# The second layer's depthwise convolution summed in PSUM, one channel tile after the other

## The chip, the cores and the metric

The kernel runs on one core of a Trainium2 chip. The metric is device time in microseconds (us) of one execution, as the median of several. The core has TensorE (PE in the profile; its weight loads are PEld), VectorE (DVE), ScalarE (ACT), GpSimd (POOL) and SyncE (SP, which here only issues DMAs). SBUF is the working memory. PSUM, into which TensorE writes, has room for 4096 fp32 values in each of 128 partitions; GpSimd does not touch it.

## The reference

Sixteen images of 256 channels and 32 x 32 positions go through two layers, all in fp32.

The first layer (group norm, softmax attention with four heads, projection, residual) is not touched by the change. The second layer, shortened:

```python
pos = conv_general_dilated(x, conv_w, padding=1, feature_group_count=256)   # depthwise 3 x 3
x = x + pos + conv_b                          # shortcut
q, k, v = split(windows(x) @ wqkv.T + bqkv)   # windows of 15 x 15, eight heads of 32
q, k = softplus(l2_normalize(q)), softplus(l2_normalize(k))
kv   = einsum('bhnd,bhne->bhde', k, v) * SCALE
ksum = sum(k) + EPS
out  = einsum('bhnd,bhde,bhn->bhne', q, kv, 1 / einsum('bhnd,bhd->bhn', q, ksum))
x = unwindow(out) + x
x = x + ((x @ wfc1.T + bfc1) @ wfc2.T + bfc2)
```

## The kernel before, in words

An image is held with channels in the partitions: two channel tiles `t` of 128 x 1024. The two layers run one after the other; the first takes some two thirds of the time, and its output goes through device memory (`layer_out`). What follows is the second layer, `layer1`.

**The shape of the work.** Every product of TensorE that has to be as exact as fp32 is made from an upper and a lower part of each factor: ScalarE rounds a tile to its upper part (`x1_u`, `x2_u`), GpSimd subtracts it to get the lower part (`x1_l`, `x2_l`), and TensorE adds three products. Each engine has its own program, an order written out by hand in a function `image(b, p, sl, ...)`; engines meet only at semaphores. A `wait_ge` holds back everything behind it on its engine. Nothing is planned by a scheduler, so the order of the lines in `image` is the order of the work. Images 0, 1, 14 and 15 are written out; a loop runs over the rest, two at a time.

**One image, b.** TensorE goes through `PRODUCTS1`: five `kv` products (keys and values of two window tiles each, the last of one) with `q 0` and `q 1` between them, `norm` (sums of the squares of q by head), `den` and `num` (the attention of the image before, b - 1), `state` 0 and 1 (the tables of this image), `mlp` 0 and 1 of image b - 1, and `state 2`. A product goes to the next of four slots in PSUM in turn (`SLOTS1 = 4`, each of two banks, so the four fill PSUM); before it is written, `pe.wait_ge(to.free, ...)` waits until the product that had the slot before has been read. Kv products are read by VectorE (`add_bias`), q, norm and den by ScalarE (`q_parts`, `q_ln_norm`, `reciprocal`), num, state and mlp by VectorE (`weighted`, `tables`, `finish`).

**The convolution runs one image ahead.** ScalarE's `prepare(b + 1, t)` copies the image into a frame of zeros (`y_pad`, L1203) and writes the centre tap, the residual and the bias into `x1` in SBUF (L1206). VectorE adds the eight other taps, each `x1 = y_pad shifted * tap + x1` over 128 x 1024 (L1359). `convolve(b + 1, taps)` does each tap for tile 0 and then for tile 1, so that a tap's predecessor in its own tile is one instruction back. In the order of VectorE: tap 0 behind `add_bias 0`, taps 1 and 2 behind `add_bias 1`, tap 3 behind `add_bias 2`, tap 4 behind `add_bias 4`, and taps 5 to 7 (six instructions) behind `weighted`, before `tables`. When the eighth tap of a tile is done, ScalarE's `upper_x1` puts the image into window order (L1215, five copies) and rounds it (L1220); GpSimd's `lower_x1` (L1567) makes the lower part, and the next image's products may start.

**ScalarE's order in an image:** `prepare` for both tiles, `q_parts` 0 and 1 (L1229, L1232), `k_square` (L1263), `q_ln_norm 0` (L1241), `reciprocal 0` (L1283, L1286), `q_ln_norm 1`, `k_rnorm` (L1267, L1269), `q_rnorm 0` (L1248), `reciprocal 1`, `k_softplus` (L1273, L1275), `upper_x2` for both (L1290), `q_softplus 0`, `q_rnorm 1`, `upper_x1` for both, `q_softplus 1`, `reorder` for both (L1299).

**GpSimd's order:** `clamp_q` 0 and 1 (L1551), `normalise_q 0` (L1557), `add_attention` for both (L1563, with `x1w` of the image before), `lower_x2` for both (L1572), `normalise_q 1` (L1557), `lower_x1` for both (L1567). The MLP products wait for `lower_x2`.

**VectorE's others:** `k_norms` (L1393, L1396), `split_v` (L1384), `k_normalise` (L1401 to L1410; `k_softplus` waits for it), `weighted` (L1444; GpSimd's `add_attention` waits for it), `tables` (L1430, L1432), `finish` (L1451).

**SyncE** loads image b + 2 into `y_in` once `centred` says that L1206 has read the one before, and then stores the output of image b - 1.

Of the kernel before, what the change touches and what calls it, by code (L numbers as in the profile page):

```python
# [71 lines left out]
def needed(count):  # L72


    return not isinstance(count, int) or count > 0
# [817 lines left out]
EDGES = WINDOWS[WHOLE][0]  # L893

TILES = [(w, WINDOWS[w][0] + i * 113, 113 - i) for w in range(WHOLE) for i in range(2)] + [(None, EDGES, sum(CUT))]
SLOTS1 = 4


def orders(image, windows):
# [29 lines left out]
def layer1(nc, y, vectors, taps, wqkvT, kv_bias, fc1, fc2T, out):  # L929
# [19 lines left out]
    with ExitStack() as ctx:  # L949
# [39 lines left out]
        def flat(tile, width):  # L989
# [6 lines left out]

        slots = [(ctx.enter_context(nc.psum_tensor(f"slot1_{i}", [P, 2 * HALF], F32)),
                  sem(f"slot1_full{i}"), sem(f"slot1_free{i}")) for i in range(SLOTS1)]
        early = [tile for tile, _, _ in slots]
        tail_slots = Slots(slots, [name for name in PRODUCTS1 if name[0] in OF_LAST], U0 + (B - 1) * U)  # L1000
        (vectors_in, centre_made, framed, w_in, c_step, consts, w_split, mlp_made, w_ready, y_loaded, padded,
# [193 lines left out]

        @block.scalar
        def _(act):
            def prepare(b, t):

                act.wait_ge(y_loaded, DMA * (b + 1))  # L1200
                if needed(8 * b):
                    act.wait_ge(tapped[t], 8 * b)
                nc.scalar.copy(y_pad[:, t, 1:SIDE + 1, 1:SIDE + 1], image_view(y_in[:, t, :])).then_inc(padded, 1)  # L1203
                if needed(ORDERS * (CT * (b - 1) + t + 1)):
                    act.wait_ge(ordered, ORDERS * (CT * (b - 1) + t + 1))
                nc.scalar.activation(x1[:, t, :], y_in[:, t, :], ACT.Identity, scale=centre[:, t:t + 1],  # L1206
                                     bias=conv_b[:, t:t + 1]).then_inc(centred, 1)

            def upper_x1(b, p, sl, t):
# [93 lines left out]
            act.wait_ge(centre_made, 1)  # L1303
            act.wait_ge(framed, 1)
            for t in range(CT):
                prepare(0, t)
            for t in range(CT):
                upper_x1(0, 0, None, t)
            act.wait_ge(consts, 1)

            def image(b, p, sl, first=False, last=False):
                if not last:
                    prepare(b + 1, 0)
                    prepare(b + 1, 1)
                q_parts(sl, b, 0)
                q_parts(sl, b, 1)
                k_square(sl, b)
                q_ln_norm(sl, b, 0)
                if not first:
                    reciprocal(sl, b, 0)  # L1320
                q_ln_norm(sl, b, 1)
                k_rnorm(b)
                q_rnorm(b, 0)
                if not first:
                    reciprocal(sl, b, 1)
                k_softplus(b)
                if not first:
                    upper_x2(b, 0)
                    upper_x2(b, 1)
                q_softplus(sl, b, 0, first)  # L1330
                q_rnorm(b, 1)
                if not last:
                    upper_x1(b + 1, 1 - p, sl, 0)
                    upper_x1(b + 1, 1 - p, sl, 1)
                q_softplus(sl, b, 1, first)
                if not first:
                    reorder(sl, b, 0)
                    reorder(sl, b, 1)
# [7 lines left out]

        @block.vector
        def _(dve):
            def convolve(b, taps_):

                around = [(dy, dx) for dy in range(3) for dx in range(3) if (dy, dx) != (1, 1)]
                for n in taps_:
                    dy, dx = around[n]
                    for t in range(CT):
                        if n == 0:
                            dve.wait_ge(centred, CT * b + t + 1)
                        else:
                            dve.wait_ge(tapped[t], 8 * b + n)
                        nc.vector.scalar_tensor_tensor(  # L1359
                            out=image_view(x1[:, t, :]), in0=y_pad[:, t, dy:dy + SIDE, dx:dx + SIDE],  # L1360
                            scalar=tap[:, t, 3 * dy + dx:3 * dy + dx + 1], in1=image_view(x1[:, t, :]), op0=ALU.mult,
                            op1=ALU.add).then_inc(tapped[t], 1)

            def add_bias(sl, b, u):

# [87 lines left out]

            dve.wait_ge(vectors_in, 2 * DMA)
            nc.vector.tensor_scalar(centre[:], tap[:, :, 4], 1.0, None, ALU.add).then_inc(centre_made, 1)
            convolve(0, range(4))

            dve.wait_ge(w_in, 6 * DMA)
            nc.vector.tensor_copy(w_u[:], w_f).then_inc(w_split, 1)
            dve.wait_ge(w_split, 1)  # L1460
            nc.vector.tensor_tensor(w_l[:], w_f, w_u[:].bitcast(F32), ALU.subtract).then_inc(w_split, 1)
            convolve(0, range(4, 8))
            dve.wait_ge(mlp_made, 1)
            for m in range(CT):
                nc.vector.tensor_copy(m_u[:, m, :], early[m][:, 0:C]).then_inc(w_split, 1)
# [8 lines left out]
            def image(b, p, sl, first=False, last=False):  # L1474
                add_bias(sl, b, 0)
                if not last:
                    convolve(b + 1, (0,))
                add_bias(sl, b, 1)
                if not last:
                    convolve(b + 1, (1, 2))  # L1480
                add_bias(sl, b, 2)
                if not last:
                    convolve(b + 1, (3,))
                add_bias(sl, b, 3)
                add_bias(sl, b, 4)
                if not last:
                    convolve(b + 1, (4,))
                k_norms(b)
                split_v(sl, b)
                k_normalise(b)  # L1490
                if not first:
                    weighted(sl, b, 0)
                    weighted(sl, b, 1)
                if not last:
                    convolve(b + 1, (5, 6, 7))
                tables(sl, b, 0)
                tables(sl, b, 1)
                if not first:
# [140 lines left out]
```

## Time and profile before

| | us |
|---|---|
| median of three runs | 3075.09 |
| lowest and highest | 3068.26, 3076.15 |
| the profiled execution's own time | 3069.54 |
| its span, first to last instruction | 3067.80 |
| PE busy | 2683.1 (87%) |
| PEld busy | 2124.3 (69%) |
| DVE busy | 1989.1 (65%) |
| POOL busy | 1943.3 (63%) |
| ACT busy | 1938.1 (63%) |

The profile is of one execution on the chip. Busy times are of the whole span, so they mix the two layers; the second begins at about 2080 us. A group of instructions is written as line, engine, operation, output and inputs by name, their sizes, and how many there were. In a timeline, neighbouring instructions of one kind are merged: `x6` with a duration is that of the six together. Square brackets behind a row give how long its engine had been idle before it, and what it was waiting for. Lines are those of the kernel before. The granted clock of TensorE (PEclk) is a share of 2.4 GHz: 0.50 is 1.2 GHz.

### The profile page before, as it was taken

Reading aid. Unit: us, or ns where it says so; the run is one execution under the profiler, and the core shown is the slowest. Engines: PE = TensorE matmul, PEld = TensorE weight load, DVE = VectorE, ACT = ScalarE, POOL = GpSimd, SP = SyncE. Lnnn points to the kernel's source line nnn. Section 1 sums busy time; section 2 is a strip of 40 time slices with the busy share of each in tenths; the row PEclk is TensorE's granted clock in tenths of the full one; section 3 lists DMA queues with packets and bytes.
Section 4 is the critical chain, followed back from the end, with each engine's and each line's share of the span. In section 5 each row is a group of like instructions: output and inputs, shape, how many; then the busy total and the mean of one; then the engine's idle time right before and its main releaser. Section 6 shows DMA issues by size and latency. Waiting matters only on the chain. (4 is left out here: it accounts for less than half of the span.)

```text
span 3067.8 us, 36826 instructions
## 1 busy us (share of the span) xinstructions
PE 2683.1 (87%) x12136; PEld 2124.3 (69%) x12136; DVE 1989.1 (65%) x2013; ACT 1938.1 (63%) x2104; POOL 1943.3 (63%) x810
## 2 busy tenths in 40 slices
PE   4899999999999999999999999985788888788787
PEld 3677777777777777777777777763677667667666
DVE  3565555646556465564655555536988999989983
ACT  3666666676666666666666666663656666666664
POOL 2677767676676776767777767673535544644643
PEclk8999999999999999999999999997889899999999
DMA  3133222322233222422233222302010010010000
GB/s 96 42 80 93 72 58 77 94 68 75 55 92 92 56 75 57 113 69 62 68 73 98 68 62 71 81 26 97 14 55 28 27 55 27 27 55 27 27 28 28
DMA packets 56128, 189.35 MB, mean 62 GB/s; under 512 B 8083, under 2 KB 10390, under 8 KB 56086
## 3 DMA queue, kind: packets, MB, share of 16 engines
q1 hardware_dynamic: 56086, 188.80, 22.7%
q8 instruction: 25, 0.41, 0.1%
q14 instruction: 17, 0.14, 0.0%
HBM read 54.55 MB, written 33.55 MB: 29 GB/s over the span
## 5 line engine op out<-in xcount | busy, mean ns | idle before, releaser
L812 POOL TENSOR_TENSOR p_l<-p_f,p_u 128x1024 fp32r<-128x1024 f32 x512 | 1222.6, 2401 | 567.2 <-ACT p_u L531 565.0
L526 ACT ACTIVATE p_f<-slot 128x1024 f32<-128x1024 f32 x512 | 524.7, 1025 | 472.3 <-PE slot L379 469.1
L646 DVE TENSOR_REDUCE neg_max<-slot 128x1 f32<-128x1024 f32 x512 | 598.0, 1214 | 132.3 <-PE slot L352 131.6
L531 ACT CAST p_u<-p_f 128x1024 fp32r<-128x1024 f32 x512 | 537.6, 1050 | 16.2
L1359 DVE SCALAR_TENSOR_TENSOR x<-y_pad,tap,x 128x1024 f32<-128x1024 f32 x256 | 448.7, 1806 | 7.3 <-ACT x L1206 7.1
L352 PE MATMUL slot<-key,qry 128*128 128x512 f32 x1024 | 316.3, 411 | 84.0 <-DVE yt L679 27.0
L398 PE MATMUL av<-p_l,v_on 128*128 128x512 f32 x1024 | 331.3, 405 | 43.6 <-POOL p_l L812 42.6
L377 PE MATMUL slot<-qry,key 128*128 128x512 f32 x1024 | 327.7, 401 | 14.8 <-DVEq L717 11.0
L1551 POOL TENSOR_SCALAR q_w<-q_w 128x1024 f32<-128x1024 f32 x32 | 88.7, 2773 | 394.0 <-ACT q_w L1241 394.0
L393 PE MATMUL av<-p_u,v_on 128*128 128x512 f32 x1024 | 332.5, 406 | 5.2 <-DVE o_n L664 5.2
L395 PE MATMUL av<-p_u,v_lo 128*128 128x512 f32 x1024 | 327.5, 401 | 0.0
L379 PE MATMUL slot<-qry,key 128*128 128x512 f32 x1024 | 322.0, 395 | 0.0
L352 PEld LDWEIGHTS slot<-key,qry 128*128 128x128 f32 x1024 | 183.5, 190 | 176.1 <-ACT p_f L526 39.0
L398 PEld LDWEIGHTS av<-p_l,v_on 128*128 128x128 f32 x1024 | 190.5, 191 | 110.1 <-POOL p_l L812 67.6
L377 PEld LDWEIGHTS slot<-qry,key 128*128 128x128 f32 x1024 | 191.3, 191 | 62.4 <-DVEq L717 11.5
L395 PEld LDWEIGHTS av<-p_u,v_lo 128*128 128x128 f32 x1024 | 195.6, 191 | 46.2
L379 PEld LDWEIGHTS slot<-qry,key 128*128 128x128 f32 x1024 | 194.5, 190 | 46.5
L393 PEld LDWEIGHTS av<-p_u,v_on 128*128 128x128 f32 x1024 | 184.1, 190 | 54.3 <-issue 9.2
L664 DVE COPY o_n<-av 64x1024 f32<-64x1024 f32 x64 | 77.9, 1217 | 159.0 <-PE av L398 158.6
L504 ACT ACTIVATE qk_u<-slot,vecs 128x1024 fp32r<-128x1024 f32 x64 | 71.4, 1116 | 170.4 <-PE slot L304 170.4
L638 DVE TENSOR_TENSOR v_lo<-slot,v_on 128x1024 fp32r<-128x1024 f32 x32 | 39.2, 1224 | 198.5 <-ACT v_on L514 198.5
L1073 PE MATMUL slot<-w_u,x_u 128*113 128x512 f32 (+2 forms) x288 | 123.2, 428 | 46.6 <-POOL x_l L1567 46.6
(171 smaller groups left out, 5075.7 us busy)
## 6 DMA issues: line engine op xcount, KB each, us to landing
qry<-qk_u SPq DMA_DIRECT2D x128, 256.0 KB, 4.8
key<-qk_u SPq DMA_DIRECT2D x128, 256.0 KB, 4.7
xt<-in_x SPq DMA_DIRECT2D x16, 1024.0 KB, 7.1
yt<-in_x SPq DMA_DIRECT2D x16, 1024.0 KB, 4.8
key<-qk_l SPq DMA_DIRECT2D x64, 256.0 KB, 5.0
qry<-qk_l SPq DMA_DIRECT2D x64, 256.0 KB, 4.6
layer_out<-yt SPq DMA_DIRECT2D x16, 1024.0 KB, 4.8
y_in<-layer_out SPq DMA_DIRECT2D x16, 1024.0 KB, 4.8
```

The costliest lines, as they stand in the source:

```text
L352: mm = nc.tensor.matmul(out[:, n], qry1[:, h % HEADS0, i * P:(i + 1) * P], key1[:, h % HEADS0, n], start=True, stop=True)
L377: nc.tensor.matmul(out[:, n], key1[:, h, jj], qry1[:, h, n], start=True, stop=False)
L379: mm = nc.tensor.matmul(out[:, n], key2[:, s, jj], qry2[:, s, n], start=False, stop=True)
L393: nc.tensor.matmul(av[:, n], upper, p_u[:, r, n], start=(j == 0), stop=False)
L395: nc.tensor.matmul(av[:, n], lower, p_u[:, r, n], start=False, stop=False)
L398: mm = nc.tensor.matmul(av[:, n], upper, p_l[:, r, n], start=False, stop=(j == JT - 1))
L526: nc.scalar.activation(p_f[:, g % WHOLE_RING, :], src[:], ACT.Exp, scale=SCALE).then_inc(it.free, 1)
L531: nc.scalar.copy(p_u[:, g % RING, :], p_f[:, g % WHOLE_RING, :]).then_inc(p_u_ready, 1)
L646: nc.vector.tensor_reduce(neg_max[:, i:i + 1], src[:], AX.X, ALU.max, negate=True).then_inc(it.free, 1)
L812: nc.gpsimd.tensor_tensor(p_l[:, g % RING, :], p_f[:, g % WHOLE_RING, :], p_u[:, g % RING, :].bitcast(F32), ALU.subtract).then_inc(p_l_rea ...
L1073: mm = nc.tensor.matmul(o, l, r, start=(n == 0), stop=(n == len(terms) - 1))
L1359: nc.vector.scalar_tensor_tensor(out=image_view(x1[:, t, :]), in0=y_pad[:, t, dy:dy + SIDE, dx:dx + SIDE], scalar=tap[:, t, 3 * dy + dx:3 ...
```

## The change

One product slot is given up, and its two banks become one tile, `conv`. The centre tap is written by ScalarE into `conv` instead of `x1`; taps 0 to 6 read and write `conv`; tap 7 reads `conv` and writes `x1` in SBUF, from where the rest goes on as before. As there is one `conv` for both channel tiles, tile 1 begins when all eight taps of tile 0 are done, and the taps of a tile follow each other directly. ScalarE's `prepare` is split into `pad` and `begin_conv`; `begin_conv` of tile 1 now stands behind `k_square`. On VectorE the taps are placed anew: two of tile 0 behind each of `add_bias` 0, 1, 2 and 4, two of tile 1 behind `split_v`, and six of tile 1 behind `weighted`. The wait for `ordered`, that `x1` has been read, moves from ScalarE to tap 7.

```diff
-SLOTS1 = 4
+SLOTS1 = 3
...
+        conv = ctx.enter_context(nc.psum_tensor("conv", [P, 2 * HALF], F32))
...
-            def prepare(b, t):
+            def pad(b, t):
                 act.wait_ge(y_loaded, DMA * (b + 1))
                 if needed(8 * b):
                     act.wait_ge(tapped[t], 8 * b)
                 nc.scalar.copy(y_pad[:, t, 1:SIDE + 1, 1:SIDE + 1], image_view(y_in[:, t, :])).then_inc(padded, 1)
-                if needed(ORDERS * (CT * (b - 1) + t + 1)):
-                    act.wait_ge(ordered, ORDERS * (CT * (b - 1) + t + 1))
-                nc.scalar.activation(x1[:, t, :], y_in[:, t, :], ACT.Identity, scale=centre[:, t:t + 1],
+            def begin_conv(b, t):
+                earlier = 8 * b if t == 0 else 8 * (b + 1)
+                if needed(earlier):
+                    act.wait_ge(tapped[1 - t], earlier)
+                act.wait_ge(padded, CT * (b + 1))
+                nc.scalar.activation(conv[:], y_in[:, t, :], ACT.Identity, scale=centre[:, t:t + 1],
                                      bias=conv_b[:, t:t + 1]).then_inc(centred, 1)
...
             for t in range(CT):
-                prepare(0, t)
+                pad(0, t)
+            for t in range(CT):
+                begin_conv(0, t)
...
             def image(b, p, sl, first=False, last=False):
                 if not last:
-                    prepare(b + 1, 0)
-                    prepare(b + 1, 1)
+                    pad(b + 1, 0)
+                    pad(b + 1, 1)
+                    begin_conv(b + 1, 0)
                 q_parts(sl, b, 0)
                 q_parts(sl, b, 1)
                 k_square(sl, b)
+                if not last:
+                    begin_conv(b + 1, 1)
                 q_ln_norm(sl, b, 0)
...
-            def convolve(b, taps_):
+            def convolve(b, t, taps_):
                 for n in taps_:
                     dy, dx = around[n]
-                    for t in range(CT):
-                        if n == 0:
-                            dve.wait_ge(centred, CT * b + t + 1)
-                        else:
-                            dve.wait_ge(tapped[t], 8 * b + n)
-                        nc.vector.scalar_tensor_tensor(
-                            out=image_view(x1[:, t, :]), in0=y_pad[:, t, dy:dy + SIDE, dx:dx + SIDE],
-                            scalar=tap[:, t, 3 * dy + dx:3 * dy + dx + 1], in1=image_view(x1[:, t, :]), op0=ALU.mult,
-                            op1=ALU.add).then_inc(tapped[t], 1)
+                    if n == 0:
+                        dve.wait_ge(centred, CT * b + t + 1)
+                    else:
+                        dve.wait_ge(tapped[t], 8 * b + n)
+                    if n == 7 and needed(ORDERS * (CT * (b - 1) + t + 1)):
+                        dve.wait_ge(ordered, ORDERS * (CT * (b - 1) + t + 1))
+                    to = x1[:, t, :] if n == 7 else conv[:]
+                    nc.vector.scalar_tensor_tensor(
+                        out=image_view(to), in0=y_pad[:, t, dy:dy + SIDE, dx:dx + SIDE],
+                        scalar=tap[:, t, 3 * dy + dx:3 * dy + dx + 1], in1=image_view(conv[:]), op0=ALU.mult,
+                        op1=ALU.add).then_inc(tapped[t], 1)
...
-            convolve(0, range(4))
+            convolve(0, 0, range(8))
...
-            convolve(0, range(4, 8))
+            convolve(0, 1, range(8))
...
                 add_bias(sl, b, 0)
-                    convolve(b + 1, (0,))
+                    convolve(b + 1, 0, (0, 1))
                 add_bias(sl, b, 1)
-                    convolve(b + 1, (1, 2))
+                    convolve(b + 1, 0, (2, 3))
                 add_bias(sl, b, 2)
-                    convolve(b + 1, (3,))
+                    convolve(b + 1, 0, (4, 5))
                 add_bias(sl, b, 3)
                 add_bias(sl, b, 4)
-                    convolve(b + 1, (4,))
+                    convolve(b + 1, 0, (6, 7))
                 k_norms(b)
                 split_v(sl, b)
+                    convolve(b + 1, 1, (0, 1))
                 k_normalise(b)
...
                     weighted(sl, b, 0)
                     weighted(sl, b, 1)
-                    convolve(b + 1, (5, 6, 7))
+                    convolve(b + 1, 1, range(2, 8))
                 tables(sl, b, 0)
```

## Rows read from the trace of the kernel before

**Rows 1.** The waits from 2150 us on: engine, line, waited for: us in total, times, longest us.

```profile
ACT x1wb L1215 <- DVE x L1359: 49.4, 9, 6.9
...
PE slot L1073 <- POOL x_l L1572: 71.1, 16, 8.4
```

**Rows 2.** GpSimd's timeline: start us, us, engine line op out<-in xcount [idle before <-releaser].

```profile
2219.29 4.82 POOL L1567 TENSOR_TENSOR x_l<-x1wa,x_u 128x1024 fp32r<-128x1024 f32 x2 [3.75 <-ACT x_u L1220]
...
2977.23 4.82 POOL L1567 TENSOR_TENSOR x_l<-x1wb,x_u 128x1024 fp32r<-128x1024 f32 x2 [3.78 <-ACT x_u L1220]
```

**Rows 3.** ScalarE's timeline in one image.

```profile
2404.46 1.24 ACT L1206 ACTIVATE x<-y_in,vecs,centre 128x1024 f32<-128x1024 f32 x1
...
2424.29 1.10 ACT L1241 ACTIVATE q_w<-slot,tiny 128x1024 f32<-128x1024 f32 x1
...
2425.74 1.02 ACT L1283 ACTIVATE x<-slot 128x1024 f32<-128x1024 f32 x1 [0.36 <-PE slot L1158]
...
2429.34 0.35 ACT L1269 ACTIVATE krn<-kln,unlift 128x72 f32<-128x72 f32 x1
...
2452.40 1.47 ACT L1215 COPY x1wa<-x 128x450 f32<-128x450 f32 x5 [6.86 <-DVE x L1359]
```

**Rows 4.** VectorE's timeline in the same image.

```profile
2421.96 2.47 DVE L1359 SCALAR_TENSOR_TENSOR x<-y_pad,tap,x 128x1024 f32<-128x1024 f32 x2
...
2429.73 0.44 DVE L1401 TENSOR_TENSOR knw<-krn,ksq 128x72 f32<-128x72 f32 x1 [1.11 <-ACT krn L1269]
...
2430.70 0.23 DVE L1407 TENSOR_TENSOR knw<-knw,krn 128x72 f32<-128x72 f32 x1
...
2430.97 2.56 DVE L1410 TENSOR_TENSOR k_w<-k_in,knw 128x2304 f32<-128x2304 f32 x1
...
2435.66 1.22 DVE L1444 TENSOR_TENSOR x<-slot,x 128x1024 f32<-128x1024 f32 x1 [0.68 <-PE slot L1158]
...
2436.81 16.76 DVE L1359 SCALAR_TENSOR_TENSOR x<-y_pad,tap,x 128x1024 f32<-128x1024 f32 x6
```

**Rows 5.** GpSimd's timeline in the same image.

```profile
2431.78 3.98 POOL L1557 TENSOR_TENSOR q_w<-q_f,q_w 128x1024 f32<-128x1024 f32 x1
...
2435.71 5.67 POOL L1563 TENSOR_TENSOR x<-x1wa,x 128x1024 f32<-128x1024 f32 x2
...
2441.35 6.63 POOL L1572 TENSOR_TENSOR x_l<-x,x_u 128x1024 fp32r<-128x1024 f32 x2
...
2447.94 3.35 POOL L1557 TENSOR_TENSOR q_w<-q_f,q_w 128x1024 f32<-128x1024 f32 x1
```

**Rows 6.** GpSimd's timeline in the last image, which has no taps.

```profile
3014.82 4.66 POOL L1563 TENSOR_TENSOR x<-x1wa,x 128x1024 f32<-128x1024 f32 x2
...
3019.45 4.67 POOL L1572 TENSOR_TENSOR x_l<-x,x_u 128x1024 fp32r<-128x1024 f32 x2
```

**Rows 7.** The timeline of all engines, GpSimd and VectorE side by side.

```profile
2398.99 2.36 POOL L1567 TENSOR_TENSOR x_l<-x1wb,x_u 128x1024 fp32r<-128x1024 f32 x1
...
2399.15 2.48 DVE L1451 SCALAR_TENSOR_TENSOR x<-slot,mlp_bias,x 128x1024 f32<-128x1024 f32 x2 [0.16 <-DVE ks L1432]
```

**Rows 8.** Two lines by source: xcount: duration ns min/median/max, first and last start, forms.

```profile
L1359 DVE SCALAR_TENSOR_TENSOR x<-y_pad,tap,x x256: 1265/1276/3408, 2088.6 to 2974.5; 128x1024 f32<-128x1024 f32 x128
...
L1451 DVE SCALAR_TENSOR_TENSOR x<-slot,mlp_bias,x x32: 1272/1284/1285, 2221.8 to 3060.6; 128x1024 f32<-128x1024 f32 x32
```

**Rows 9.** TensorE by stretches: from:to us, busy of PE (and PEld), PEclk, DMA share, GB/s.

```profile
2401.40:2421.10 19.70, 19.62 (x78) 14.90 (x78) 0.92 0.28 106
...
2448.00:2455.21 7.21, 7.18 (x24) 5.58 (x24) 0.76 0.00 0
...
2459.90:2478.30 18.40, 18.33 (x78) 13.93 (x78) 1.00 0.30 114
...
3024.00:3029.90 5.90, 5.72 (x25) 1.00 0.00 0
...
3029.90:3031.70 1.80, 1.71 (x15) 1.00 0.00 0
```

More of the change, by code:

```diff
@@ L1486, in image @@
                 if not last:
-                    convolve(b + 1, (4,))
+                    convolve(b + 1, 0, (6, 7))
                 k_norms(b)
                 split_v(sl, b)
+                if not last:
+                    convolve(b + 1, 1, (0, 1))
                 k_normalise(b)
```

## The prediction

> **What bounds the kernel now.** I read the waits of the second layer first, then the POOL timeline for the period of one image, then one image engine by engine. The first layer (up to about 2080 us) is untouched by the diff and is left out.
>
> The waits show two things at the end of every image: ScalarE waits up to 6.9 us for a tap of VectorE (L1359) before it can reorder the next image, and TensorE waits for GpSimd (L1572) before the MLP products [rows 1]. From one start of `lower_x1` (L1567) to the one 13 images later (the first and the last of 14 such rows) it is 2977.23 - 2219.29 = 757.94 us, so an image takes 58.30 us [rows 2]. There are 14 such periods, those of images 1 to 14; image 0 and the last are of another make.
>
> In the image whose products start at 2401.48 us, the taps between `weighted` and `tables` take 16.76 us for six [rows 4], 2.79 each, while the floor of one is 1.265 to 1.276 us and its longest 3.408 [rows 8]. In the same stretch GpSimd takes 6.63 us for the two of L1572 and 3.35 for L1557 [rows 5]; in the last image, which has no taps, the two of L1572 take 4.67, 2.33 each [rows 6]. 1.0 of the 3.3 us of one GpSimd instruction is therefore waiting for VectorE, and 2.1 of the 3.4 us of one tap is waiting for GpSimd: they take turns. A VectorE instruction of the same kind with one tensor in PSUM (L1451) does not do this: two of them ran in 2.48 us beside a GpSimd subtraction that kept its 2.36 [rows 7], and over all 32 it spread only from 1272 to 1285 ns [rows 8]. A tap that adds to PSUM has one SBUF input, as L1451 has, and I count it as free of the turns.
>
> **The change, step by step,** in the times of that image, from one profiled execution. A tap alone is 1.276 us. Two now alternate between channel tiles and start 1.19 apart (2.47 for two, less 1.28) [rows 4]; in sequence each waits for the one before. Dependent instructions start 0.04 after the end of the last (L1407 takes 0.23, L1410 starts 0.27 after it [rows 4]), so a chained tap costs 1.31, 0.12 more.
>
> Tap with its sum in PSUM: no row has VectorE writing PSUM. The nearest is L1451, PSUM in, 1.284 us against 1.276 [rows 8]. From below L1359's minimum 1.265; from above its longest, 3.408, if the turns remained. I take 1.28.
>
> The Trainium skill, "VectorE: DVE Perf Modes", section on the TRN2 errata, charges a VectorE instruction 120 cycles with a PSUM source against 58 from SBUF, at 0.96 GHz an estimated 65 ns more per tap, against this change. By that page four taps on the path would add 0.26 us an image, an estimated 4 us in all. The rows of this trace differ: 8 ns [rows 8].
>
> *Up to the last kv product.* Four runs of one to four taps become three pairs (2.50 us each), inside the waits for products. The pads and the first `begin_conv` stand where ScalarE waits anyway. Nothing.
>
> *Taps 6 and 7, then `begin_conv` of tile 1.* The pair starts at 2421.96, so tap 7 starts at 2423.27 and ends at 2424.55. ScalarE reaches `begin_conv(b+1, 1)` behind `k_square`, where it waits for tap 7, and everything queued behind it (`q_ln_norm`, `reciprocal`, `k_rnorm`) waits too. The instruction is the old L1206, 1.24 us, next start 1.14 later [rows 3]. So L1241 moves from 2424.29 [rows 3] to 2424.59 + 1.14 = 2425.73: +1.44 on the path. ScalarE idled 0.36 before L1283 [rows 3] and that is used up, so from the second L1241 on the shift is +1.01 (L1283 at 2425.73 + 1.02 = 2426.75 against 2425.74): `krn` starts at 2430.35, and GpSimd's L1557 may start at 2431.78 + 1.01 = 2432.79.
>
> *Two taps before `k_normalise`.* They start where VectorE idled 1.11 us (from 2428.62 [rows 4], 0.05 later now) and take 2.50, so L1401 starts at about 2431.1 instead of 2429.73, and L1410 at 2432.33 instead of 2430.97: +1.36.
>
> *The turn that stays.* L1410 has two SBUF inputs and L1557 still meets it: 3.98 us [rows 5] for about 2.37. L1410 holds first, by 2432.79 - 2432.33 = 0.46 us (0.81 now). L1557 then ends as now, 4.74 after L1410's start (2435.71 - 2430.97): 2437.07.
>
> *GpSimd without turns.* The two of L1563 take 4.66 instead of 5.67, the two of L1572 4.67 instead of 6.63 [rows 5, 6]: 2437.07 + 4.66 + 4.67 = 2446.40, and the MLP may start at 2446.44, against 2448.00. L1557 of tile 1 takes 2.39 and ends at 2448.8 instead of 2451.3.
>
> *Last six taps.* VectorE's L1444 shifts from 2435.66 to 2436.26 (it then follows its twin, not TensorE), so the taps start at 2437.41 and end 5 x 1.31 + 1.28 = 7.83 later, at 2445.24 instead of 2453.57. ScalarE is free for `upper_x1` at 2452.40 - 6.86 = 2445.54 [rows 3], now about 0.3 later for the delays above, 2445.85; so it waits for no tap. Its four pieces take 4.94, until 2450.8; both L1567 (2.4 each) follow L1557: 2448.8 + 4.8 = 2453.6.
>
> *What is late next: TensorE itself.* It runs MLP and the third state before the next kv: 2446.44 + 5.87 at full clock (24 matmuls in 5.9 us at 1.00 [rows 9]) or 7.2 with the granted clock at 0.76 [rows 9], then about 0.1 and 1.6 to 1.8 for the state [rows 9]. The next image's products start between 2454.0 and 2455.6, at or behind the 2453.6 of GpSimd.
>
> *The clock.* The 78 matmuls of kv and q took 19.70 us at a mean granted clock of 0.92 and 18.40 at 1.00 (2.4 GHz); TensorE had idled about 2.6 us ahead of each [rows 9]. With MLP, state and kv back to back nothing is idle ahead of kv, and I count 18.40, 1.3 less than in the walk; the state and the MLP, with idle time ahead of them still, I leave between their two durations.
>
> *Three slots.* `kv 2` waits for `kv 0` and so on, each freed several us earlier. The nearest are `den 0` (needs q 1 freed by ScalarE's L1232) and `mlp 1`, which now waits for `tables 0`: free at about 2447.1, needed at 2449.4. `kv 0` waits for `finish 0`, about 2450.9. No cost while the taps are short; without that cover `mlp 1` is first.
>
> *Sum.* A period is 2454.0 - 2401.48 = 52.5 to 54.1, less 1.3: 51.2 to 52.8, and 52.0 in the middle. 14 x (52.0 - 58.3) = -88 us. Once: eight chained taps per tile at the start and `begin_conv(0, 1)` waiting between (+0.5), and image 0, where no GpSimd stretch is freed to pay for the delays (+0.4). SP's load of `y_in` is released about 18 us later in the image (`centred` of tile 1), with the store queued behind it not due before the next image and the pads needing it 30 us on: nothing. Total -87 us: the profiled execution's 3069.54 (span 3067.80) becomes 2982.5; it lies 5.6 below the median of the three runs, 3075.09, and against that median it is 2988.
>
> **Rivals.**
>
> *The turn flips.* If L1557 starts before L1410, VectorE waits for it: L1410 from 2435.18, `weighted` and with it L1563 at 2439.25 instead of 2437.07. The period is 54.2, the gain 14 x 4.1 - 1 = 56 us, time 3019. It decides where L1410 is 0.46 us later than worked out, a tap of 1.5 us (four taps ahead of L1410, two ahead of L1557). For it: so small a margin. Against: L1410 led in the image shown, by 0.81.
>
> *A sum in PSUM is slow.* VectorE reads and writes the same bank in every element; if that halves the rate, a tap starts every 2.4 us. Then VectorE bounds the image: taps, `add_bias` and norms reach L1401 about 7 us later, and the last six need 13 more after `weighted`; through `upper_x1` and L1567 a period is about 61.5 us, 14 x 3.2 = 45 us slower, time 3120. The break-even is a tap of about 1.95 us (ten taps on the path, plus the flipped turn, plus the first pairs outgrowing the waits for products). For it: no row shows such a write. Against: L1451 reads PSUM at full rate [rows 8].
>
> *The turns remain.* If the second SBUF input were not the cause, the six taps would take 17 us as now and the +1.4 would stay: period 59.8, time 3097. Against it stands [rows 7].
>
> *More gain.* If the MLP always runs at full clock and ScalarE's write to PSUM is shorter, a period is 50.8 and the time 2971.
>
> **How the numbers follow.** Forecast 0.66 (2968 to 3003), turn flipped or as much lost to slots or clock 0.17, more gain than 2968 0.04, slow PSUM 0.05, turns remaining 0.04, a bound I have missed that leaves the time as it was 0.04. About 0.3% (9 us) is what a measurement can tell here. Faster 0.88, same 0.03, slower 0.09. The range 2966 to 3034 holds the first two for the most part and leaves out the rest.
>
> **What would show it.** L1359's line at 1.27 to 1.30 us with no long ones; L1572 at 2.33 and L1563 at 2.33; L1557 still 3.98 on tile 0, 2.39 on tile 1; no wait of ScalarE for a tap at `upper_x1`, a short one at `begin_conv`; starts of L1567 52 us apart; the granted clock at 1.00 over kv and q. The forecast is wrong if a tap lasts over 1.5 us, if L1557 leads L1410, or if `mlp 1` waits for `tables`.

## The result

The changed kernel takes 3014.55 us (median of four, 3012.68 to 3015.64) against 3072.2 for the kernel before (four runs, one of them beside these). The ratio is 0.9817, 95% interval 0.9804 to 0.9830. It is faster by 57.6 us; the forecast was 2988, some 87 below the 3075.09 it started from. The profiled execution has a span of 3012.2 us against 3067.8.

The page of the changed kernel: busy time by engine, and the line of the taps.

```profile
PE 2654.4 (88%) x12136; PEld 2111.9 (70%) x12136; DVE 1916.4 (64%) x2013; ACT 1937.8 (64%) x2104; POOL 1856.7 (62%) x810
...
L1373 DVE SCALAR_TENSOR_TENSOR conv<-y_pad,tap,conv 128x1024 f32<-128x1024 f32 x224 | 288.1, 1286 | 16.0 <-ACT conv L1212 11.2
```

VectorE is busy 72.7 us less and GpSimd 86.6 us less, with as many instructions as before. Time that they had spent waiting for each other is gone, net of what they now wait for each other in new places. The same line by source: duration in ns, minimum/median/maximum.

```profile
L1373 DVE SCALAR_TENSOR_TENSOR conv<-y_pad,tap,conv x224: 1275/1290/1291, 2092.7 to 2916.1; 128x1024 f32<-128x1024 f32 x112
...
L1373 DVE SCALAR_TENSOR_TENSOR x<-y_pad,tap,conv x32: 1279/1280/1282, 2102.0 to 2917.4; 128x1024 f32<-128x1024 f32 x32
```

No tap is over 1.291 us, where the longest had been 3.408 [rows 8]. The starts of `lower_x1` in the changed kernel, the first and last of 14 (start, duration, engine, line):

```profile
2223.68 4.76 POOL L1583 TENSOR_TENSOR x_l<-x1wa,x_u 128x1024 fp32r<-128x1024 f32 x2
...
2921.52 4.77 POOL L1583 TENSOR_TENSOR x_l<-x1wb,x_u 128x1024 fp32r<-128x1024 f32 x2
```

(2921.52 - 2223.68) / 13 = 53.68 us an image, against 58.30 [rows 2]. Forecast were 52.0. The waits of ScalarE for taps at `upper_x1` [rows 1] are gone, and others stand in their place. The changed kernel's waits from 2150 us on: us in total, times, longest.

```profile
PE slot L1144 <- ACT k_w L1281: 117.5, 16, 17.5
POOL x L1579 <- DVE x L1458: 77.1, 16, 17.0
ACT k_w L1279 <- DVEq L1427: 66.5, 16, 6.9
...
PE slot L1074 <- POOL x_l L1588: 13.6, 7, 8.4
...
ACT conv L1212 <- DVE x L1373: 4.3, 14, 0.3
```

ScalarE's `k_softplus` (L1279) now waits some 4 us an image for VectorE's `k_normalise`, GpSimd's `add_attention` (L1579) waits for `weighted` (L1458), and TensorE's states (L1144) wait for `k_softplus`. All three lead back to one place. The lines have moved with the edit: the floor of `ksq` is L1410 (L1396 before), the instructions of `k_normalise` shown are L1415, L1419, L1421 and L1424 (L1401, L1405, L1407, L1410), the clamp is L1567 (L1551), `normalise_q` L1573 (L1557), `add_attention` L1579 (L1563), `lower_x1` L1583 (L1567) and `lower_x2` L1588 (L1572). VectorE's timeline, with a row of GpSimd's, in the image whose products start at 2389.6 us:

```profile
2413.91 1.06 DVE L1410 TENSOR_SCALAR ksq<-ksq 128x72 f32<-128x72 f32 x1
...
2418.82 0.23 DVE L1415 TENSOR_TENSOR knw<-krn,ksq 128x72 f32<-128x72 f32 x1
...
2419.35 0.65 DVE L1419 TENSOR_SCALAR knw<-knw 128x72 f32<-128x72 f32 x1
...
2419.91 2.35 POOL L1573 TENSOR_TENSOR q_w<-q_f,q_w 128x1024 f32<-128x1024 f32 x1
2420.03 2.32 DVE L1421 TENSOR_TENSOR knw<-knw,krn 128x72 f32<-128x72 f32 x1
2422.39 2.56 DVE L1424 TENSOR_TENSOR k_w<-k_in,knw 128x2304 f32<-128x2304 f32 x1
```

L1421 is the same instruction on 72 elements a partition that took 0.23 us before [rows 4]. It takes 2.32 now and ends 0.09 after L1573: GpSimd began its instruction first and VectorE had to wait for all of it. Before, L1557 had begun behind VectorE's large instruction and taken 3.98 [rows 5]. The turn has flipped, and it flips in 14 of the 16 images (L1421's median over the 16 is 2328 ns); in image 0 it is L1419 that is held, for 2.39 us, and the last image has no taps. A few us ahead there is a second surprise: L1410, 0.20 before, takes 1.06 (median of the 16: 1060 ns). And there is a third: L1419, 0.20 us before (L1405), takes 0.65 (median 649 ns). GpSimd's timeline of the changed kernel in the same image:

```profile
2413.88 2.77 POOL L1567 TENSOR_SCALAR q_w<-q_w 128x1024 f32<-128x1024 f32 x1 [24.47 <-ACT q_w L1247]
...
2417.18 2.77 POOL L1567 TENSOR_SCALAR q_w<-q_w 128x1024 f32<-128x1024 f32 x1 [0.54 <-ACT q_w L1247]
...
2426.49 4.69 POOL L1579 TENSOR_TENSOR x<-x1wa,x 128x1024 f32<-128x1024 f32 x2 [4.22 <-DVE x L1458]
2431.12 4.72 POOL L1588 TENSOR_TENSOR x_l<-x,x_u 128x1024 fp32r<-128x1024 f32 x2
2435.78 2.43 POOL L1573 TENSOR_TENSOR q_w<-q_f,q_w 128x1024 f32<-128x1024 f32 x1
```

L1410 starts together with the first clamp, and ends 1.09 us behind the clamp's start. L1419 starts 2.17 us behind the start of the second clamp, and ends 0.05 behind its end. The three groups below are free of turns, as forecast (4.69, 4.72 and 2.43 against 5.67, 6.63 and 3.35 [rows 5]), but they start after 4.22 us of idle time. TensorE in that image, by stretches (busy, PEclk, DMA share, GB/s): the products of kv and q, and the first two states.

```profile
2389.90:2408.10 18.20, 18.20 (x79) 1.00 0.14 58
...
2429.30:2436.10 6.80, 6.73 (x39) 0.63 0.00 0
```

The kv products run at the full clock, in images 2 to 15, and there MLP, state and kv follow each other without a gap. Before, kv ran at 0.83 to 0.92 in 12 of the 16 images and at 1.00 in four, with TensorE idle for 2.6 us ahead of it in images of either kind; so the gap alone does not say which clock follows. Over the first 3.7 us of the states of the changed kernel the granted clock is 0.50.

### The profile page after: what moved, and what is told of

The parts are those of the page before. It is cut to its first block and busy times, and to the rows that moved or that the text cites. A ratio compares the mean times of both kernels' runs of the same rounds, so it can differ in the third digit from the quotient of the medians.

```text
span 3012.2 us, 36894 instructions
## 1 busy us (share of the span) xinstructions
PE 2654.4 (88%) x12136; PEld 2111.9 (70%) x12136; DVE 1916.4 (64%) x2013; ACT 1937.8 (64%) x2104; POOL 1856.7 (62%) x810
## 5 line engine op out<-in xcount | busy, mean ns | idle before, releaser
L1567 POOL TENSOR_SCALAR q_w<-q_w 128x1024 f32<-128x1024 f32 x32 | 88.4, 2765 | 403.0 <-ACT q_w L1247 403.0
L1373 DVE SCALAR_TENSOR_TENSOR conv<-y_pad,tap,conv 128x1024 f32<-128x1024 f32 x224 | 288.1, 1286 | 16.0 <-ACT conv L1212 11.2
L1144 PE MATMUL slot<-v,k_w 128*128 128x130 f32 x512 | 92.3, 347 | 117.5 <-ACT k_w L1281 117.5
L1144 PEld LDWEIGHTS slot<-v,k_w 128*128 128x128 f32 x512 | 86.8, 257 | 120.9 <-ACT k_w L1281 119.6
```

The costliest lines, as they stand in the source:

```text
L1144: mm = nc.tensor.matmul(o[:, at_:at_ + P + 2], k_w[:, n, t * P:(t + 1) * P], v, start=(i == 0), stop=(i == len(mine) - 1))
L1373: nc.vector.scalar_tensor_tensor(out=image_view(to), in0=y_pad[:, t, dy:dy + SIDE, dx:dx + SIDE], scalar=tap[:, t, 3 * dy + dx:3 * dy + dx ...
```

## The experiments

The first theory, A: the gain is that of the second SBUF input taken from the taps; what is missing of it went to the flipped turn, and the flip comes of L1410's 0.86 us, which the start of the first clamp costs. L1419's 0.45 us is no part of it. Rivals: the order of the taps made the gain; TensorE at the end of the image sets the period whatever happens ahead of it; the missing slot costs. Each period below is read as above, from 14 starts of `lower_x1`.

**The sum back in SBUF.**

```diff
-        conv = ctx.enter_context(nc.psum_tensor("conv", [P, 2 * HALF], F32))
+        conv = sb("conv", [P, 2 * HALF])
```

> The changed kernel with conv in SBUF instead of PSUM; order, waits and three slots as in the changed kernel. Theory A (the gain is all from the second SBUF input of the tap): taps beside two-input GpSimd instructions take up to 3.4 us again, L1573, L1579 and L1588 3.3 to 4.0, and the time goes above the kernel before: 3070 to 3110. Rival B (the gain came from the new order of the taps and of begin_conv): time stays at 3015 to 3035 with taps at 1.28.

Measured: 3180.54 us, ratio 1.0334 (1.0312 to 1.0356), a period of 65.05. The timeline of `sum_in_sbuf`, VectorE and GpSimd behind `weighted`:

```profile
2478.76 15.70 DVE L1373 SCALAR_TENSOR_TENSOR conv<-y_pad,tap,conv 128x1024 f32<-128x1024 f32 x5
...
2483.41 6.63 POOL L1588 TENSOR_TENSOR x_l<-x,x_u 128x1024 fp32r<-128x1024 f32 x2
```

And of its waits from 2150 to 3050 us, one row (total, times, longest):

```profile
PE slot L1074 <- DVEq L1451: 83.1, 13, 6.6
```

The tap is back at 3.1 us and the two of L1588 at 6.63, exactly as [rows 5]. So the memory of the sum is the cause, and the order is none of the gain: without PSUM, order and slot together cost 105 us. That is more than A had said (up to 3110). The wait row names one part of it: `mlp 1` waits for the slot of `state 0`, which `tables 0` (L1451) frees only behind the six slow taps, 6.4 us an image.

**The same with four slots**, which leaves the order alone.

```diff
-        conv = ctx.enter_context(nc.psum_tensor("conv", [P, 2 * HALF], F32))
+        conv = sb("conv", [P, 2 * HALF])
-SLOTS1 = 3
+SLOTS1 = 4
```

> The changed kernel with conv in SBUF and SLOTS1 = 4: the order of the change alone, without PSUM and without the lost slot. Theory A (sum_in_sbuf was 105 us slower than before for two reasons: the order puts weighted 2.7 us later into the image and makes the turns come later, and mlp 1 waits for tables 0 behind six slow taps, 6.4 us an image): without the slot wait the period is near 63 instead of 65.05, since ScalarE's upper_x1 still waits for the last tap; time 3135 to 3155. Rival B (the third slot makes nearly all of it): a period of 59 to 60, time 3085 to 3100.

Measured: 3145.14 us, ratio 1.0230 (1.0196 to 1.0264), period 63.10. A holds. The slot is worth 1.95 us an image here and the order 4.80. That order still holds two things back: GpSimd leads the turn (L1421's median is 2326 ns), and TensorE waits for `tables 0` 14 times, 44.3 us in all, now ahead of `state 2`. How the 4.80 divides between them was not tested.

**Three slots in the kernel before.**

```diff
-SLOTS1 = 4
+SLOTS1 = 3
```

> The kernel before with SLOTS1 = 3 and nothing else, one slot unused. Theory A (three slots cost nothing where taps are 1.28, but here tables 0 comes late behind six slow taps, and mlp 1 now waits for it): 0 to 2 us an image, 3072 to 3100. Rival B (three slots are free in any case): 3072 within 0.3%. If the state's product is held by a slot anywhere else, TensorE's waits will name it.

Measured: 3089.51 us, ratio 1.0043 (1.0027 to 1.0059), period 59.04. Its waits from 2150 to 3050 us hold one row that the kernel before has not:

```profile
PE slot L1073 <- DVEq L1437: 38.7, 14, 3.1
```

Again `mlp 1` behind `tables 0`, 2.8 us an image, of which 0.74 reaches the period. In the changed kernel no such row is left: with six taps of 1.29 us behind `weighted`, no product waits for the missing slot.

**Taps out of the way of `k_normalise`.**

```diff
                 split_v(sl, b)
-                if not last:
-                    convolve(b + 1, 1, (0, 1))
                 k_normalise(b)
...
-                    convolve(b + 1, 1, range(2, 8))
+                    convolve(b + 1, 1, range(8))
```

> The changed kernel with the two taps of tile 1 moved from ahead of k_normalise to behind weighted (eight there instead of six). Theory A (the turn flipped: in the changed kernel L1573 of tile 0 starts 30.30 us into the image and holds VectorE's L1421 for 2.3 us, and all behind it): k_normalise now starts when krn is ready, 28.2 us into the image, its large instruction at 29.5, 0.8 ahead of L1573; L1421 takes 0.23, the period falls from 53.68 to 51.4 to 52, the time from 3014.5 to 2985 (2978 to 2993). Rival B (the period is set by TensorE: state at half clock, MLP, state, kv in a row; the flip only fills slack): period stays at 53 or more, time 3005 or more. Rival C: eight chained taps behind weighted (10.5 us) become late for upper_x1 and tables: a wait of ScalarE for L1373 of over 0.5 us, time 3000.

Measured: 2983.45 us, ratio 0.9703 (0.9685 to 0.9722), period 51.55. The timeline of `taps_late`, VectorE and GpSimd:

```profile
2400.05 1.06 DVE L1410 TENSOR_SCALAR ksq<-ksq 128x72 f32<-128x72 f32 x1
...
2404.99 0.23 DVE L1421 TENSOR_TENSOR knw<-knw,krn 128x72 f32<-128x72 f32 x1
2405.25 2.56 DVE L1424 TENSOR_TENSOR k_w<-k_in,knw 128x2304 f32<-128x2304 f32 x1
...
2406.06 3.98 POOL L1571 TENSOR_TENSOR q_w<-q_f,q_w 128x1024 f32<-128x1024 f32 x1
```

L1410 is still held, but VectorE leads by 0.81 us again, as before the change, and GpSimd's instruction takes its 3.98. The kernel is 31 us faster than the changed one, where 26.5 were missing from the forecast. That TensorE sets the period whatever comes (rival B) is refuted. Of rival C there is a trace: ScalarE waited for a tap once, 0.9 us, but `mlp 1` waits for `tables 0` again, 0.5 us an image (14 times, 6.8 us in all).

**`begin_conv` behind `q_ln_norm(0)`.**

```diff
-                if not last:
-                    begin_conv(b + 1, 1)
                 q_ln_norm(sl, b, 0)
+                if not last:
+                    begin_conv(b + 1, 1)
```

> The changed kernel with begin_conv(b + 1, 1) behind q_ln_norm(0) instead of ahead of it, so the first clamp of GpSimd (L1567) starts 1.3 us earlier and no longer together with VectorE's small L1410. Theory A (the start of a clamp holds a VectorE instruction on the second interface for about 0.9 us: L1410 takes 1.06 instead of 0.20 in the changed kernel, and that 0.86 is what flipped the turn with L1573): L1410 takes 0.20, k_normalise starts 0.9 earlier, L1421 takes 0.23, L1424 leads L1573 as before the change, period 51.5 to 52.3, time 2982 to 2995. Rival B (the 0.86 has another cause, or the 0.46 us of margin was wrong anyway): L1421 is held for 2.3 us still, time 3005 to 3016.

Measured: 2971.14 us, ratio 0.9667 (0.9646 to 0.9688), and in a second set of runs 2977.26, ratio 0.9678 (0.9659 to 0.9696); the period is 50.74 in both. VectorE's timeline of `begin_late`, the same place:

```profile
2397.70 0.20 DVE L1410 TENSOR_SCALAR ksq<-ksq 128x72 f32<-128x72 f32 x1
...
2402.28 0.20 DVE L1419 TENSOR_SCALAR knw<-knw 128x72 f32<-128x72 f32 x1
...
2402.78 2.56 DVE L1424 TENSOR_TENSOR k_w<-k_in,knw 128x2304 f32<-128x2304 f32 x1
```

And GpSimd's, of the same kernel:

```profile
2396.12 2.77 POOL L1567 TENSOR_SCALAR q_w<-q_w 128x1024 f32<-128x1024 f32 x1 [22.91 <-ACT q_w L1247]
...
2403.34 4.23 POOL L1573 TENSOR_TENSOR q_w<-q_f,q_w 128x1024 f32<-128x1024 f32 x1
```

The clamp starts 1.58 us ahead of L1410, and L1410 takes 0.20; L1419 takes its 0.20 too. Both taps are still ahead of `k_normalise`, and VectorE leads the turn, by 0.56. So the hold of L1410 is what had decided, but A's account of it is not complete. In the changed kernel the 0.86 us that L1410 lost pushed L1419 to where it lost another 0.45. L1424 follows 0.27 behind the start of L1421 where nothing holds that, so it would have started at 2420.30, 0.39 behind L1573. Without the 0.45 it would have started at 2419.85, 0.06 ahead of it; without both, at 2418.99, 0.92 ahead. (These are estimates from the rows of the changed kernel.) `begin_late` has its L1424 just there: 10.27 us behind the start of tap 6 of tile 0, as this estimate. Its lead is 0.56 and not 0.92 because the edit starts L1573 0.36 earlier as well. That 0.56 lies near the forecast's margin of 0.46 is chance. The period is shorter than A had said (51.5 to 52.3), and the time below its range; how much of that is the earlier L1573 was not tested.

**The flip by itself.** GpSimd's `normalise_q 0` is made to wait until `k_normalise` is done.

```diff
                 n = CT * b + t
+                if t == 0:
+                    pool.wait_ge(k_rn, 6 * b + 6)
                 pool.wait_ge(q_rn, n + 1)
```

> The changed kernel with one wait added: GpSimd's L1573 of tile 0 waits until k_normalise is done (k_rn), so VectorE's small instructions and L1424 are never held by it. Begin_conv and the taps stay where the change put them, and L1410 still takes 1.06 beside the first clamp. Theory A (the cost of the flip is that L1421 waits 2.1 us for L1573 and weighted with it, while L1573 itself gains little): L1421 takes 0.23, L1424 starts 30.7 us into the image instead of 32.8, L1573 runs from 33.4 to 35.8 without a turn, the first L1579 starts at 35.8 instead of 36.9, period about 52.5, time 2998 to 3003. That lies between the changed kernel (3014.5) and taps_late (2983), since L1573 gives up its head start. Rival B (the flip cost nothing by itself, taps_late and begin_late won by starting k_normalise earlier): time 3010 to 3020.

Measured: 2990.24 us, ratio 0.9727 (0.9698 to 0.9756), period 52.34. VectorE's timeline of `hold_for_norm`:

```profile
2407.41 0.23 DVE L1421 TENSOR_TENSOR knw<-knw,krn 128x72 f32<-128x72 f32 x1
2407.67 2.56 DVE L1424 TENSOR_TENSOR k_w<-k_in,knw 128x2304 f32<-128x2304 f32 x1
```

The period is that of A (52.5 expected); the time is 8 us below A's range. Some 2.2 us of that are the period, 3.4 a gain in image 0, which A's figure had left out, and 2.4 the first layer, which ended earlier in this profiled execution. L1410 and L1419 are still held in this kernel (1.06 and 0.65 us), so the difference is the turn's. Added idle time on GpSimd makes the kernel 24 us faster: letting VectorE's short instructions and its large one, which others wait for, go first is worth more than GpSimd's head start.

**Both edits together, and the middle.** `both_late` joins the edits of `taps_late` and `begin_late`; `one_tap_ahead` is `begin_late` with one tap ahead of `k_normalise` and seven behind `weighted`.

```diff
-                    convolve(b + 1, 1, (0, 1))
+                    convolve(b + 1, 1, (0,))
...
-                    convolve(b + 1, 1, range(2, 8))
+                    convolve(b + 1, 1, range(1, 8))
```

> The changed kernel with both edits: begin_conv of tile 1 behind q_ln_norm(0), and the two taps ahead of k_normalise moved behind weighted. In begin_late VectorE reached k_normalise 0.49 us after krn was ready (2401.75 against 2401.26); here it waits for krn alone. Theory A (L1424 is at the head of the chain through L1573 and GpSimd to the MLP): a period is 0.4 to 0.5 shorter than the 50.74 of begin_late, time 2965. Rival B (in begin_late TensorE's state at half clock ends as late as x2_l, so the period follows k_softplus or the state, which also move by 0.45 only if the clock stays): 2963 to 2972, not to be told apart; but if the eight taps behind weighted are late for upper_x1, 2975 or more.

> begin_late with one tap of tile 1 ahead of k_normalise instead of two (seven behind weighted). Theory A (two limits seen in begin_late and both_late: VectorE reaches k_normalise 0.49 us after krn with two taps ahead; with none, tables 0 ends 0.7 us late for mlp 1's slot): with one tap k_normalise follows krn and tables 0 moves back by 0.87 against 2.2 us of slack, so both limits are gone: period 50.3 against 50.74 and 51.19, the MLP's 24 matmuls in 5.9 us, time 2963 to 2968. Rival B (TensorE's state at half clock sets the end): no gain, 2971.

> begin_late unchanged, for comparison with one_tap_ahead on the same chip: 2971, period 50.74.

Measured: `both_late` 2980.06 us, ratio 0.9690 (0.9656 to 0.9724), period 51.19: longer than `begin_late`, against A. The time is that of rival B's last case (2975 or more), but its cause is another: ScalarE waited for a tap only once. The waits from 2150 to 3050 us have this row:

```profile
PE slot L1074 <- DVEq L1451: 6.7, 14, 0.6
```

This is `mlp 1` behind `tables 0` once more, now behind eight fast taps, as in `taps_late`. `one_tap_ahead` has no such row: 2965.38 us, ratio 0.9655 (0.9636 to 0.9674), period 50.48, where 50.3 was expected. The periods tell it from `begin_late` (0.26 us an image), the times of whole runs do not: the intervals overlap. The two profiles of `begin_late` show why periods are the better measure among these variants. From the last start of `lower_x1` to the end one took 91.8 us and the other 99.5, and over 24 us of that stretch the granted clock was 0.99 in the one and 0.65 in the other; nothing in the kernel differs. `one_tap_ahead` beats the kernel before by 110.7 us and the changed one by 49 us.

**What the clamp holds.**

```diff
-                dve.wait_ge(k_rn, n + 1)
-                nc.vector.tensor_scalar(ksq[:], ksq[:], NORM_MIN ** 2, None, ALU.max).then_inc(k_rn, 1)
+            def k_floor(b):
+                dve.wait_ge(k_rn, 6 * b + 1)
+                nc.vector.tensor_scalar(ksq[:], ksq[:], NORM_MIN ** 2, None, ALU.max).then_inc(k_rn, 1)
...
                 split_v(sl, b)
+                k_floor(b)
```

> The changed kernel with L1410 (the floor of ksq, one SBUF input, 128x72) moved behind split_v (two SBUF inputs, 128x1300), so that split_v now meets the start of GpSimd's first clamp. Theory A (whatever VectorE reads through the second interface is held for the first 1.1 us of a clamp, which itself has one input): split_v takes 2.4 instead of 1.50 and the small one 0.20, time as the changed kernel, 3014 within 0.3%. Rival B (only the one-input form is held, or only by an instruction that starts after the clamp): split_v takes 1.50, k_normalise comes 0.86 earlier, the turn with L1573 goes back to VectorE and the time to 2990.

Measured: 2983.10 us, ratio 0.9705 (0.9685 to 0.9724), period (2890.12 - 2219.91) / 13 = 51.55. VectorE's timeline of `floor_after_split`:

```profile
2403.64 1.50 DVE L1398 TENSOR_TENSOR v_cut<-v,cut_mask 128x1300 f32<-128x1300 f32 x1
2405.07 1.03 DVE L1412 TENSOR_SCALAR ksq<-ksq 128x72 f32<-128x72 f32 x1
```

And GpSimd's, of the same kernel:

```profile
2403.73 4.04 POOL L1570 TENSOR_SCALAR q_w<-q_w 128x1024 f32<-128x1024 f32 x1 [24.45 <-ACT q_w L1247]
```

Neither theory has it. `split_v` begins 0.09 us ahead of the clamp and takes its 1.50; it is the clamp that is held, 4.04 instead of 2.77. When `split_v` ends at 2405.14 the small one is held in its turn, until 2406.10, 0.96 later. So either instruction can hold the other, whichever began first, and the hold that begins with a clamp lasts 1.0 to 1.1 us and not the whole of it. Two things moved the time. The held clamp pushes `normalise_q` (L1573 in the changed kernel) back by 0.7 us, and the large instruction of `k_normalise` comes 0.5 us earlier, as the one that lost 0.45 keeps its 0.20 here; VectorE leads the turn again, by 0.81. It is near the number of rival B (2990), for another reason.

| kernel | sum in | slots | turn | period, us | median, us |
|---|---|---|---|---|---|
| before | SBUF | 4 | VectorE | 58.30 | 3072 to 3076 |
| three slots before | SBUF | 3 | VectorE | 59.04 | 3089.51 |
| sbuf, four slots | SBUF | 4 | GpSimd | 63.10 | 3145.14 |
| sum in sbuf | SBUF | 3 | GpSimd | 65.05 | 3180.54 |
| **the change** | PSUM | 3 | GpSimd | 53.68 | 3014.55 |
| hold for norm | PSUM | 3 | VectorE | 52.34 | 2990.24 |
| taps late | PSUM | 3 | VectorE | 51.55 | 2983.45 |
| both late | PSUM | 3 | VectorE | 51.19 | 2980.06 |
| floor after split | PSUM | 3 | VectorE | 51.55 | 2983.10 |
| begin late, two sets | PSUM | 3 | VectorE | 50.74 | 2971.14, 2977.26 |
| one tap ahead | PSUM | 3 | VectorE | 50.48 | 2965.38 |

The change is thus the sum of three: order +4.80, slot +1.95, PSUM -11.37 us an image; 58.30 + 4.80 + 1.95 - 11.37 = 53.68. The sizes hold for this order of taking the steps and not by themselves: in the kernel before, the slot cost 0.74. The period of the change is also 1.34 longer than with the turn put right (`hold_for_norm`).

## Why the forecast was right, and where not

The time lies inside the range and moved the way that was forecast, but the likeliest case (2968 to 3003, with 0.66) did not come true: the first rival did. It gave a period of 54.2 and 3019 us, with a chance of 0.17 that it shared with a like loss to slots or clock, and the measurement is 53.68 and 3014.55. The range held because it had room for this rival; the way to the flip that the rival named, a tap of 1.5 us, was not the way it came.

Two clamps of GpSimd in the kernel before, with a row of VectorE, in the image of [rows 4]; the step that failed turns on them:

```profile
2425.58 2.76 POOL L1551 TENSOR_SCALAR q_w<-q_w 128x1024 f32<-128x1024 f32 x1 [24.23 <-ACT q_w L1241]
...
2427.00 0.20 DVE L1396 TENSOR_SCALAR ksq<-ksq 128x72 f32<-128x72 f32 x1
...
2429.05 2.76 POOL L1551 TENSOR_SCALAR q_w<-q_w 128x1024 f32<-128x1024 f32 x1 [0.70 <-ACT q_w L1241]
```

- *The turns, and a tap with its sum in PSUM.* Right. 1.290 us against the 1.28 taken and 1.276 in SBUF: 14 ns more. The estimate of 65 ns from the Trainium skill, "VectorE: DVE Perf Modes", section on the TRN2 errata, does not show in these runs.
- *Chained taps.* Right: two took 2.61 with the second's end, 1.32 from start to start, against 1.31. (Tap 7, with one wait more, began 1.41 behind tap 6.)
- *Taps 6 and 7, and `begin_conv`.* Nearly right for the first `q_ln_norm`: ScalarE waited 0.3 us for tap 7, L1212 took 1.21 and not 1.24, and counted from `k_square` the shift was 1.55 us against the 1.44 of the walk. The walk then took 0.36 us of idle time before `reciprocal` as used up; ScalarE still waited 0.2 us there, and `normalise_q` came 1.38 us later instead of 1.01.
- *Two taps before `k_normalise`.* Here it failed. The walk let L1410 keep its 0.20 us. The moved `begin_conv` had also moved the first clamp, by these 1.55 us, right on top of L1410. The walk counted clamps as harmless. In the rows above L1396 began 1.42 us behind the start of a clamp and took 0.20. But L1401 began 0.68 behind the start of the next and took 0.44 [rows 4], where its like L1403 takes 0.23: it ended 1.12 us behind the clamp's start, in this image and in 14 others. That a clamp holds VectorE could be read before the change. The step after it, *the turn that stays*, then had the wrong leader. Its margin was 0.46 and would have been 0.92 without any hold, 0.37 for the later `normalise_q` and 0.09 for the earlier L1424; against it stood 0.86 at L1410 and, following from that, 0.45 at L1419. `begin_late` shows that the lead comes back without the first hold, and `hold_for_norm` what the flip costs.
- *GpSimd without turns; the last six taps; three slots.* Right, with 4.69, 4.72 and 2.43 us, no wait for a tap at `upper_x1` in the images of the loop, and no wait for a slot.
- *What is late next: TensorE.* Right in kind, for another reason. `mlp 0` begins in the image shown as the second state ends, 0.2 us behind the end of L1588. The states are late because they wait for `k_softplus` (117.5 us against 47.3 before), and their mean granted clock was 0.63.
- *The clock.* Right: kv and q in 18.4 us at 1.00.
- *The sum.* From the start of the products of image 1 to those of image 15 it was 752.6 us instead of 816.2: 63.6 won and not 88. Image 0 went from 47.9 to 52.3 us, +4.4 instead of +0.4; there too L1410 (1.07 us) and L1419 (2.39 us) were held. The start of the layer cost 0.4 us, as forecast. Another 3.1 us in the profiled execution are the first layer's, which ends between 2080 and 2084 us in profiles of these kernels, whatever is changed in the second. -63.6 + 4.4 + 0.4 + 3.1 = -55.7; the spans differ by 55.6.
- *The rival prices.* "The turns remain" was given as 3097. `sum_in_sbuf` is that case, and took 3180.54, with a period of 65.05 and not 59.8. The walk had left out of it what it says itself, that `mlp 1` is first to suffer when the taps are long (1.95 us an image), and the flip, which `sum_in_sbuf` has too; how much of the rest is the flip was not tested.

## What to carry to other kernels

Where VectorE and GpSimd take turns, count the SBUF inputs of the VectorE instruction, and its `tensor_scalar`s with one input too; an accumulator in PSUM takes one away, at 14 ns a time here, and here it was worth more than the product slot and the less favourable order that it cost (11.37 us an image against 1.95 and 4.80). After such a change the places where the two still meet decide by tenths of a microsecond who goes first, and a short instruction on the path can stand behind a long one: list every meeting in the new order, with the new times, and do not carry over that one was harmless in the old. If the wrong engine leads, a wait that holds the long one back is a gain (24 us here), and moving the instruction that shifts the meeting is a larger one (37 to 43 us).

## What the runs showed of the hardware

Which engine is held depends on who began first, and beside GpSimd's `tensor_tensor` VectorE waits until that has ended: L1421, 72 elements a partition, took 2.33 us beside L1573. The Trainium skill, "SBUF — State Buffer", section "Who interferes with whom", says that a VectorE instruction with two SBUF inputs contends with a GpSimd one that reads SBUF, and, of VectorE in a mode that takes both ports, that whoever issues first has the shared pair for the whole instruction. For GpSimd's `tensor_tensor` the runs agree. For its one-input clamp (2.77 us) they differ: L1410 ended 1.09 us behind a clamp's start, and L1401 of the kernel before, with two SBUF inputs, 1.12 behind one; and `split_v`, with two SBUF inputs, which began 1.5 to 1.8 us behind the start of a clamp in the kernel before, took its 1.50 us in all 16 images. VectorE's `tensor_scalar` on 128x72 was held too, though it has one input: for 0.86 us beside a clamp and for 2.2 us beside L1573 in image 0 (2.39 us instead of 0.20). The same section counts `tensor_scalar` among the instructions that can take both ports, and here the runs agree; the walk had counted inputs only.

Not settled: L1419 takes 0.65 us instead of 0.20 where it starts 2.2 us behind the start of the second clamp, and ends 0.05 us behind the clamp's end, in 14 of 16 images of the changed kernel and of `hold_for_norm`. The `tensor_tensor` L1417, which starts 1.9 to 2.5 us behind a clamp's start, keeps its 0.23 there. So the end of a clamp holds the one kind and not the other; no run was made to find out why.

ScalarE's write of 128x1024 to PSUM took 1.208 us against 1.237 to SBUF.
